# Routing by raw rows, maxima and 16-bit one-hots, and another order in block 1, in a two-layer decoder

### Which function is being tuned?

```python
for _ in range(2):                                     # layer 0
    z_norm = z * rsqrt(mean(z * z) + 1e-6) * norm_w
    scores = softmax(z_norm @ router_w)                # 2048 tokens x 8 experts
    top, idx = top_k(scores, 2)
    top = top / (sum(top) + 1e-9)
    z = z + sum_k top[k] * swiglu(z_norm, w1[idx[k]], w3[idx[k]], w2[idx[k]])
# layer 1: self-attention (causal softmax), linear cross-attention, then one
# mixture of 8 experts (top 2, biases) plus a shared expert of 512 hidden
```

### What does the change do?

Routing: the raw rows X are transposed instead of the normalised rows, and the logits come out by tokens (128 x 8 for each of 16 token tiles) with the norm's weight folded into the router's; the token's norm is multiplied in afterwards. ScalarE sums the squares and makes the normalised rows; `NORMW` is applied to the gathered rows in the tiles of layer 0. The two best experts come from maxima instead of from all pairs. The sums over earlier token tiles are done by 15 more matmuls instead of by a scan. The one-hots are compared in 16 bits with the token tile innermost. The loads and sums of the first pass of layer 0 move into the second routing, quarter by quarter. The scatter of tile j waits for tile j-2 to have landed instead of j-1. In block 1 the mask matmuls write half as many columns, and every engine's order of stages is another one.

```diff
 def max_masks(pe, g, b, n, half):
-        if n < KC:
+        if n < KC and not g.padded:
+            pe.matmul(R.strip(name, r).rearrange("p (e k) -> p e k", e=2)[:, :, P:S], g.IDENTB[:], g.HIDB[:].unsqueeze(1).broadcast_to([P, 2, P]),
+                      start=True, stop=False, skip_group_check=True)
+        elif n < KC:
...
 def route_tokens(nc, g, dram, layer, turn):
     def logits(pe, b):
-            last = pe.matmul(R.bank(("lg", b))[0:E, :], g.RW[:, c, :], g.ZNT[:, c, BT * P * b:BT * P * (b + 1)], start=(c == 0), stop=(c == KC - 1))
+        for t in range(BT * b, BT * (b + 1)):
+            for c in range(KC):
+                last = pe.matmul(R.bank(("lt",))[:, E * t:E * (t + 1)], g.ZNT[:, c, P * t:P * (t + 1)], w[:, c, :], start=(c == 0), stop=(c == KC - 1))
...
+    def top_two(dve, step):
+        order_of = order.unsqueeze(1).broadcast_to(each)
+        step(dve.scalar_tensor_tensor(g.RANK[:], g.LOGIT[:], 0.0, order_of, ALU.is_equal, ALU.mult))
+        step(dve.tensor_reduce(g.TOP[:], g.RANK[:], AX.X, ALU.max))
+        step(dve.tensor_tensor(g.CHOSEN[:, 0, :, :], g.RANK[:], spread(g.TOP[:]), ALU.is_equal))
+        step(dve.scalar_tensor_tensor(g.LEFT[:], g.CHOSEN[:, 0, :, :], -BIG, g.LOGIT[:], ALU.mult, ALU.add))
...
     def place_pairs(dve, step):
-        for n, by in enumerate((1, 2, 4, 8)):
-            dst = g.RUN[n % 2]
-            step(dve.tensor_copy(dst[:, 0:by, :], src[:, 0:by, :]))
-            step(dve.tensor_tensor(dst[:, by:NT, :], src[:, by:NT, :], src[:, 0:NT - by, :], ALU.add))
...
-            wide = [P, NT, P]
-            dve.tensor_tensor(g.OS[:, n, :, :], row_number.unsqueeze(1).broadcast_to(wide), g.PS[:, n, :].unsqueeze(2).broadcast_to(wide), ALU.is_equal).then_inc(g.onehot_ready, 1)
+            wide = [P, P, NT]
+            dve.tensor_tensor(g.OS[:, n, :, :], g.ROWN[:], g.PSH[:, n, :].unsqueeze(1).broadcast_to(wide), ALU.is_equal).then_inc(g.onehot_ready, 1)
...
     def count(pe):
+        for by in range(1, NT):
+            last = pe.matmul(bank[:, E * by:NT * E], g.TRIB[:, 1, :], both[:, 0:E * (NT - by)], start=False, stop=True, skip_group_check=True)
...
         def _(sp):
+            if turn:
+                token_loads(sp, g, 0)
...
         def _(act):
             for b in range(BLOCKS):
+                if turn:
+                    act.wait_ge(g.g_used, b + 1)
+                if layer == 0:
+                    for t in range(BT * b, BT * (b + 1)):
+                        last = act.activation(g.ZN[:, t, :], X[:, t, :], ACT.Square, scale=D ** -0.5, accum_out=g.SQ[:, t:t + 1])
+                    last.then_inc(g.squares_summed, 1)
...
+            if layer == 0:
+                for b in range(BLOCKS):
+                    act.wait_ge(g.rms_ready, (k - 1) * BLOCKS + b + 1)
+                    for t in range(BT * b, BT * (b + 1)):
+                        last = act.activation(g.ZN[:, t, :], X[:, t, :], ACT.Copy, scale=g.TRSTD[:, t:t + 1])
+                    last.then_inc(g.zn_ready, 1)
             act.wait_ge(g.logits_ready, k)
             act.activation(g.SCORE[:], g.LOGIT[:], ACT.Exp).then_inc(g.scores_exp, 1)
...
         def _(pe):
-            src = g.ZN if layer == 0 else X
             for b in range(BLOCKS):
-                if layer == 0:
-                    pe.wait_ge(g.zn_ready, (k - 1) * BLOCKS + b + 1)
+                if turn:
+                    pe.wait_ge(g.g_used, b + 1)
...
 def expert_tiles(nc, g, dram, out, layer, turn):
             def scatter(j):
-                if j:
-                    landed(j - 1)
+                if j >= 2:
+                    landed(j - 2)
...
             def rows(i, c):
-                act.activation(g.ROWS_T[:, c % 2, :, :].rearrange("p c t -> p (c t)"), T[c % 2][:, 0:D], ACT.Copy).then_inc(g.t_drained, 1)
+                if layer == 0:
+                    for n in range(KC):
+                        last = act.activation(g.ROWS_T[:, c % 2, n, :], T[c % 2][:, P * n:P * (n + 1)], ACT.Copy, scale=g.NORMW[:, n:n + 1])
+                    last.then_inc(g.t_drained, 1)
...
 def attention_block_1(nc, g, dram):
         def _(pe):
             for turn in range(NB + 5):
-                if b3 is not None:
-                    tokens_outputs(pe, g, ("OY", b3, 0), "sO", g.OTS)
-                if b4 is not None:
-                    linear_queries(b4)
+                if b1 is not None:
+                    projected(first_features, ("K", b1), g.W["k"])
+                if b0 is not None:
+                    transposed(pe, g, ("XT", b0), tiles(b0), g.IDENT)
+                if b1 is not None:
+                    projected(first_tokens, ("V", b1), g.W["v"])
...
```

More of the change, by code:

```diff
@@ L1221, in moe_layer @@
             with ExitStack() as buffers:
-                route_buffers(nc, g, buffers, layer)
+                route_buffers(nc, g, buffers, layer, turn)
                 route_tokens(nc, g, dram, layer, turn)
@@ L1227, in moe_layer, with route_buffers @@
             g.moe += 1
-def route_buffers(nc, g, scope, layer):
+def route_buffers(nc, g, scope, layer, turn):
     def ab(name, shape, dt=F32):
@@ L1310, in route_tokens, with spread @@
     R.phase(names, 1)
[L1311 to L1323, removed]
+    const = iter(np.cumsum([0, E * E, E, P, TILES, TILES, NT]))
+    at = next(const)
+    parts = []
+    for end in const:
+        parts.append(g.CONST[:, at:end])
+        at = end
+    upto, order, row_number, tile_number, spare_row, token = parts
+    upto = upto.rearrange("p (a b) -> p a b", a=E)
+    each, pairs = [P, NT, E], [P, 2, NT, E]
+    def spread(col):
+        return col.unsqueeze(2).broadcast_to(each)
     def logits(pe, b):
@@ L1327, in logits @@
             R.wait_drained(pe, ("zT", b, c))
-        settle(pe, g)
-        R.wait_free(pe, ("lg", b))
-        for c in range(KC):
-            last = pe.matmul(R.bank(("lg", b))[0:E, :], g.RW[:, c, :], g.ZNT[:, c, BT * P * b:BT * P * (b + 1)], start=(c == 0), stop=(c == KC - 1))
-        R.filled(last, ("lg", b))
+        if b == 0:
+            if layer == 0:
+                pe.wait_ge(g.rwn_ready, 1)
+            else:
+                pe.wait_ge(g.router_loaded, 8 * 16)
+            R.wait_free(pe, ("lt",))
@@ new lines, in logits, with copy_transposed @@
+        w = g.RWN if layer == 0 else g.RW
+        for t in range(BT * b, BT * (b + 1)):
+            for c in range(KC):
+                last = pe.matmul(R.bank(("lt",))[:, E * t:E * (t + 1)], g.ZNT[:, c, P * t:P * (t + 1)], w[:, c, :], start=(c == 0), stop=(c == KC - 1))
+        if b == BLOCKS - 1:
+            R.filled(last, ("lt",))
+    def copy_transposed(eng, b, c):
+        R.wait_full(eng, ("zT", b, c))
+        dst, src = g.ZNT[:, c, BT * P * b:BT * P * (b + 1)], R.bank(("zT", b, c))
+        R.drained(eng.activation(dst, src, ACT.Copy) if layer or turn or c == 0 else eng.tensor_copy(dst, src), ("zT", b, c))
@@ new lines, in chosen_sums, with gates @@
+    def chosen_sums(dve, step):
+        dve.wait_ge(g.scores_exp, k)
+        step(dve.tensor_reduce(g.TMAX[:], g.SCORE[:], AX.X, ALU.add))
+        step(dve.tensor_tensor(g.PAIRS[:], g.SCORE[:].unsqueeze(1).broadcast_to(pairs), g.CHOSEN[:], ALU.mult))
+        step(dve.tensor_reduce(g.SUMS[:], g.PAIRS[:], AX.X, ALU.add))
+    def gates(dve, step):
+        step(dve.reciprocal(g.TMAX[:], g.TMAX[:]))
+        for n in range(2):
+            step(dve.tensor_tensor(g.GATE[n][:], g.SUMS[:, n, :], g.TMAX[:], ALU.mult))
+        if layer == 0:
+            step(dve.tensor_tensor(g.TOP[:], g.GATE[0][:], g.GATE[1][:], ALU.add))
+            step(dve.tensor_scalar(g.TOP[:], g.TOP[:], 1e-9, None, ALU.add))
+            step(dve.reciprocal(g.TOP[:], g.TOP[:]))
+            for n in range(2):
+                step(dve.tensor_tensor(g.GATE[n][:], g.GATE[n][:], g.TOP[:], ALU.mult))
@@ L1357, in place_pairs @@
         yield
[L1358 to L1366, removed]
+        step(dve.tensor_tensor(g.UPTO[:], upto, g.TILE[:].unsqueeze(1).broadcast_to([P, E, E]), ALU.mult))
         yield
-        step(dve.tensor_tensor(g.PLACE[:], g.PLACE[:], g.TOTAL[:], ALU.subtract))
+        step(dve.tensor_reduce(g.CUM[:], g.UPTO[:], AX.X, ALU.add))
         yield
-        step(dve.tensor_tensor(g.TILE[:], cum[:], g.TILE[:], ALU.subtract))
+        step(dve.tensor_tensor(g.BASE[:], g.CUM[:], g.TILE[:], ALU.subtract))
         yield
-        step(dve.scalar_tensor_tensor(g.PLACE[:], g.TILE[:].unsqueeze(1).broadcast_to([P, NT, E]), float(P), g.PLACE[:], ALU.mult, ALU.add))
+        R.drained(dve.scalar_tensor_tensor(g.PLACE[:], g.BASE[:].unsqueeze(1).broadcast_to(each), float(P), bank[:, 0:NT * E].rearrange("p (t e) -> p t e", e=E), ALU.mult, ALU.add), ("count",))
         yield
[L1374 to L1378, removed]
+        R.wait_drained(dve, ("count",))
+        step(dve.tensor_tensor(g.PAIRS[:], g.PLACE[:].unsqueeze(1).broadcast_to(pairs), g.CHOSEN[:], ALU.mult))
+        yield
+        step(dve.tensor_reduce(g.PF[:], g.PAIRS[:], AX.X, ALU.add))
+        yield
```

(121 more changed lines are left out.)

384 lines of the change are left out of this document (164 added, 220 removed).

### Where does the old version spend its time?

How to read it: one execution, slowest core, us unless ns; L and a number is a source line. 1 busy time by engine, 2 the same in 40 slices (tenths; PEclk the granted TensorE clock), 3 DMA queues, 4 the chain that set the end, 5 groups by cost and what they waited for, 6 DMA issues and landing times. The chain is left out here.

```text
span 1586.0 us, 27705 instructions
## 1 busy us (share of the span) xinstructions
PE 1249.6 (79%) x10128; PEld 976.6 (62%) x10129; DVE 858.8 (54%) x1825; ACT 496.3 (31%) x873; POOL 475.8 (30%) x536
## 2 busy tenths in 40 slices
PE   4688989863399999135999990799999979989960
PEld 4445555531399999114999990567777735568750
DVE  5678988756633333554333326356777844434426
ACT  1447776521122222021222220334433321114420
POOL 2344555311233332022333321021321200036641
PEclk9979999986699999666999995899999989989985
DMA  6000000009011111313111103000000051012214
GB/s 208 15 2 1 2 2 2 2 22 358 24 48 48 50 46 34 116 53 99 50 48 48 46 30 113 14 8 8 8 8 15 1 195 64 1 40 76 79 60 162
DMA packets 47108, 87.44 MB, mean 55 GB/s; under 512 B 7257, under 2 KB 30706, under 8 KB 45746
## 3 DMA queue, kind: packets, MB, share of 16 engines
q1 hardware_dynamic: 33746, 50.99, 9.3%
q0 software_dynamic: 11408, 31.74, 6.4%
q10 hardware_dynamic: 1872, 3.57, 0.6%
HBM read 62.56 MB, written 23.72 MB: 54 GB/s over the span
## 5 line engine op out<-in xcount | busy, mean ns | idle before, releaser
L1914 PE MATMUL psum<-ROWS_T,PLACE_G 128*128 128x128 f32 x3120 | 373.5, 278 | 0.0
L1914 PEld LDWEIGHTS psum<-ROWS_T,PLACE_G 128*128 128x128 f32 x3120 | 363.7, 194 | 0.7
L1724 POOL DMA_INDIRECT results<-YS,SIDX x117 | 118.3, 1011 | 311.7 <-ACT YS L1796 268.1
L1834 DVE TENSOR_TENSOR HH<-psum,SLT 128x512 f32<-128x512 f32 x78 | 54.0, 692 | 266.0 <-PE psum L1914 266.0
L1717 POOL DMA_INDIRECT XS<-rows,IDX x117 | 122.5, 1047 | 248.4 <-POOLq L1474 200.9
L1926 PE MATMUL psum<-WB,HH 128*128 x780 | 187.5, 380 | 0.1
L1926 PEld LDWEIGHTS psum<-WB,HH 128*128 128x128 f32 x780 | 139.4, 191 | 14.6 <-issue 0.5
L1824 DVE COPY PLACE_G<-WA 128x2048 f32 (+1 forms) x117 | 123.3, 1056 | 30.8 <-issue 29.4
L434 DVE TENSOR_REDUCE MX<-psum 128x4 f32<-128x1024 f32 (+1 forms) x96 | 112.6, 1218 | 47.1 <-PE psum L258 39.8
L1796 ACT ACTIVATE YS<-psum 128x256 f32<-128x256 f32 x117 | 44.9, 384 | 263.9 <-PE psum L1926 262.7
L1774 ACT ACTIVATE ROWS_T<-psum 128x256 f32<-128x256 f32 x117 | 44.6, 381 | 117.8 <-PE psum L1901 117.3
(11 more groups left out here) (349 smaller groups left out, 2211.3 us busy)
## 6 DMA issues: line engine op xcount, KB each, us to landing
PLACE_G<-results SPq DMA_DIRECT2D x24, 512.0 KB, 4.9
WA<-in_wa SPq DMA_DIRECT2D x8, 1024.0 KB, 10.5
CT<-in_ctxT SPq DMA_DIRECT2D x16, 256.0 KB, 2.7
WB<-in_wb SPq DMA_DIRECT2D x8, 512.0 KB, 11.6
rows<-SHARED SPq DMA_DIRECT2D x8, 512.0 KB, 2.8
WA<-in_wa SPq DMA_DIRECT2D x8, 512.0 KB, 7.0
X<-in_x SPq DMA_DIRECT2D x8, 256.0 KB, 12.1
WB<-in_wb SPq DMA_DIRECT2D x8, 256.0 KB, 7.3
```

The costliest lines, as they stand in the source:

```text
L1724: pool.indirect_dma_start(g.y_dram, bass.IndirectOffsetOnAxis(ap=g.SIDX[:, j:j + 1], axis=0), g.YS[:, j % XSLOTS, :], None).then_inc(g.y_s ...
L1834: dve.tensor_tensor(g.HH[:, c % 2, :, :].rearrange("p f t -> p (f t)"), H3[c % 2][:, 0:FH], g.SLT[:, c % 2, :, :].rearrange("p f t -> p (f ...
L1914: last = pe.matmul(bank[:, P * f:P * (f + 1)], g.WCUR[:, c % 2, n, FH * half + P * f:FH * half + P * (f + 1)], g.ROWS_T[:, c % 2, n, :], s ...
```

### How fast was the old version?

| | us |
|---|---|
| median of 3 runs | 1586.24 (1585.68 to 1586.36) |
| profiled execution | 1587.85, of which the span is 1586.0 |
| TensorE matmul busy | 1249.6 (79%) |
| VectorE busy | 858.8 (54%) |
| ScalarE busy | 496.3 (31%) |
| GpSimd busy | 475.8 (30%) |

### What happened to the run time?

Faster: a run takes 4.6% less time than it did.

The changed kernel takes 1512.94 us (median of 4 runs, 1507.34 to 1516.47) against 1586.02 us for the kernel before: ratio 0.9536, 95% interval 0.9506 to 0.9566, or 73 us less. The profiled execution took 1512.28 us, of which the span is 1510.3 us.

The account below looks back on a forecast made before the run. Tensor work bounds most of the kernel; the change acts mainly in the three routings, where vector and scalar steps run one behind another. Gains 31 + 28 + 6 + 8 + 4 + 7 = 84 us give 1502 us, range 1478 to 1528.

Parts of the forecast that it names:

- First routing, forecast 28 us: First routing: the same steps would give about 35 us, but 15 MB of weights and rows cannot land before about 395.
- Second routing, forecast 31 us and 2 for its tail: Second routing: earlier logits and shorter vector steps, less an Exp wait, sum to 31 us; two layer 0 tails give 4 us.
- the logits come some 25 us sooner: Second routing: dropping token statistics, the wait for normalised rows and 512-column logit passes brings logits some 25 us earlier.
- The ten steps for the two best experts: Second routing: four or five comparisons of 1.2 us become ten steps of about 0.3 us.
- The wait of 3 us that I had put in for the exponential: Second routing, counted against the gain: Exp waits for sixteen row scalings on ScalarE, about 3 us.
- Third routing, forecast 6 us less: Third routing: vector steps hide behind shared matmuls, so only the smaller logit head gains, 6 us.
- the logit head shrinks: Third routing: the logit head is the only part that gets shorter, by 6 us.
- Tiles of layer 1, forecast 8 us: Scatters: mostly the last six scatters of layer 1 and its slow landings gain, 8 us.
- GpSimd's gather and scatter alone take nearly the 3.2 us of a cycle: Scatters: a landing-awaited cycle is 2.42 us plus 0.8 us of issue; GpSimd's gather and scatter issue alone takes nearly that.
- The tails of the two passes of layer 0, forecast at 4 us: Scatters: the ends of layer 0's two passes gain 4 us together.
- Block 1, forecast 7 us: Block 1: halved masks save about 7 us of matmul time at most; new orders unknown; 7 us counted.
- The strongest way to the other side: Block 1: new order makes TensorE wait some 12 us in each of eight turns, ending about 1598 us; slower: chance 0.04.

### Why was the prediction right, and where its terms were wrong?

The prediction was 1502 us with a range of 1478 to 1528, and the kernel took 1512.94: faster, inside the range, 11 us above the middle. The sum was 84 us; 73 were measured.

That the sum came so near the result is in part luck: by the traces the second and third routing gave 25.7 us less than forecast, and the tiles of layer 1 and block 1 gave 18.1 us more.

**The main cause.** Three parts give the 73 us, taken as steps from the kernel before to the changed one. The new routing alone, with everything else as before, took 1550.35 us: 36 us less. Adding block 1's new orders and masks gave another 9.5 us. Letting the scatter wait for the landing of the tile before last, not of the last one, gave 28 us: with this one wait put back the kernel took 1540.88 us. The largest part is the chain of steps between expert passes, where TensorE had hardly anything to do; its two routings in layer 0 became 26.3 and 20.6 us shorter.

**First routing, forecast 28 us, measured 26.3.** Right, also in its reason for not being more: 15 MB of weights and rows have to land. In the run with the scatter's wait put back the last index was ready at 386.43 and four gathers were issued, yet VectorE's first copy of weights came at 394.53 and the first expert matmul at 395.91. In the changed kernel the indices came at 391.34 and the first expert matmul at 397.21, so the weights are close behind.

**Second routing, forecast 31 us and 2 for its tail, measured 20.6.** The step that failed was that the logits come some 25 us sooner. Counted from the last matmul of the first pass they came 12 us sooner (53.8 to 41.8 us). Two things were left out; they make up some 9 of the missing 13 us, and the rest was not taken apart:

- The loads of the results moved behind the end of the stage, and this end costs time. In the changed kernel no instruction and no transfer runs from 618 to 624 us; at the very end of the kernel the same cost is seen alone, 5.35 us after GpSimd's last instruction. Before, the last landing that GpSimd waits for came 26 us before this stage ended, and the change of stage took 0.5 us. That GpSimd finishing last is what costs the time is read from these three ends; no run tested it by itself. With the first two quarters loaded ahead of the end, the second routing took 69.0 us instead of 73.9.
- The logits by tokens were made at the 1.2 GHz level. The forecast took this routing to run at that level before as well, from a window behind the logits (700 to 720 us); but in the old kernel the granted clock was 1.00 from 684.8 to 692.3, where the logits were made. In the changed kernel it was 0.50 throughout: 16 matmuls per block of 512 tokens take 3.42 us, and the last 32 of them, 6.83 us, stand on the path after the last sum. At the higher level, where 16 took 1.92 us, the last 8 transposes and 32 matmuls would take some 4 us less (an estimate from 1.92 us, and 1.95 and 1.07 us for 8 transposes at the two levels).

The vector steps from logits to indices went from 29.6 to 21.8 us. The ten steps for the two best experts did take 0.29 us each (but for the one named below), and the comparison of 2048 elements went from 2.29 to 1.22 us with all operands in 16 bits, as forecast. The Trainium skill, VectorE: DVE Perf Modes, section The perf-mode tier table (the rule you actually need), gives 1224 ns for a tensor_tensor of 2048 elements in bf16 and 2293 ns in fp32; the trace has the same for fp16. The wait of 3 us that I had put in for the exponential did not come: it was ready before the tenth step. In its place came 3.8 us that I had not seen: while GpSimd added the saved rows to X (651.2 to 660.5), two VectorE instructions with two SBUF inputs took 2.05 and 2.31 us instead of 0.29, and each ended within 0.2 us after the end of a GpSimd piece. With the additions left out they took 0.29 us and the second routing 71.1 us. The Trainium skill, SBUF — State Buffer, section Who interferes with whom, says that these two kinds contend and that the later one waits for the whole of the other; the trace agrees.

**Third routing, forecast 6 us less, measured 7.3 more.** The step that failed was that the logit head shrinks. It grew from 17.3 to 20.9 us. The head is bound by TensorE, and in the new form TensorE stayed at the 1.2 GHz level to its end. With the logits of this routing alone made as before, the head took 16.9 us, the routing 128.2 instead of 132.1, and the kernel 1509.31 us (its time alone is not clear of the spread). The price of the two forms is not the difference: for a block of 512 tokens it was 1.88 us before and 1.92 us in the new form where the clock was 1.00, and 3.57 and 3.42 us where it was 0.50. With the old form the clock was 1.00 for the last 9 us of the head; with the new form it was 0.50. The other 3.4 us come later, where TensorE is full: the matmuls on the one-hots went from 0.98 to 2.7 us with the one-hots read at a stride, there are fifteen more matmuls in the count, and the shared expert's 128 matmuls took 57.7 us instead of 55.9, the first 3.6 us of them still at the 1.2 GHz level. This division was only read from the traces.

**Tiles of layer 1, forecast 8 us, measured 20.6.** The step that failed was that GpSimd's gather and scatter alone take nearly the 3.2 us of a cycle. I had counted the 0.77 us between a landing and the next scatter as GpSimd's own work. It goes away with the wait: now the scatter follows the gather by 0.3 to 0.6 us, a pair takes 2.87 us in the mean, which is what TensorE needs per tile, and the chain of waits runs through TensorE for 99.6 us of the stage. So the stretch from the first expert matmul to the last took 114.4 us instead of 125.1, which the forecast had left out; the tail behind the last matmul, for which the 8 us stood, shrank by 9.9 us (13.9 to 4.0). With the wait put back the stage took 138.6 us again. The tails of the two passes of layer 0, forecast at 4 us, gave 4.9 (2.9 and 2.0 us by that run).

**Block 1, forecast 7 us, measured 12.5 in the trace.** The masks were sized rightly (4.6 us measured against 7 at most). With the masks at full width in the new orders block 1 took 281.2 us instead of 276.6. The orders, which I had valued at nothing, give the other 8; which of them do was not taken apart. The strongest way to the other side, that the new order makes TensorE wait 12 us in each turn, did not come about.

### What carries over to other kernels?

Between two stages in which TensorE is full, price every step of the chain in the clock that TensorE has there, and look for what becomes last at the end of a stage: here getting out of one took microseconds, and a transfer issued before the end hid most of them. A wait for a landing that seems to cost nothing because another engine "would need as long anyway" is to be tested with one transfer more in flight; here it was worth 28 us. Compare two forms of the same matmul at the same granted clock before you call one dearer, and then look at which clock each of them gets: here both cost the same at either level, and the routing whose logits came from matmuls of 512 columns was 3.9 us shorter because the clock rose during them.

### What did the runs show of the hardware that I had not expected?

- Leaving a stage after GpSimd's last work took 5.35 us at the end of the kernel and 6.7 us after the last landing of the first pass; with GpSimd long done it took 0.5 us.
- TensorE was busy in 20.06 of 20.90 us at the head of the third routing and its granted clock stayed at 0.51, the 1.2 GHz level, all the while, with transposes and matmuls of 8 columns; it rose some 3.6 us into the shared expert's matmuls of 512 columns. With matmuls of 512 columns in their place it was busy in 14.99 of 16.90 us, the clock rose to 1.00 right after the first four of them (3.5 us), and the clock of the stretch was 0.80. In the run with the new routing alone the 16 matmuls for the first block's logits took 1.92 us, in a window with a granted clock of 1.00 (2.4 GHz); the last 32 took 6.83 us at 0.50.
- The execution times of the changed kernel spread over 9 us (1507.34 to 1516.47), those of the kernel before beside it over 0.7 us; beside later experiments the kernel before spread over 6 us too (1586.30 to 1591.98). The profiled executions of the experiments began the first routing anywhere from 349.4 to 354.5 us, in code that is the same in all of them. Why was not looked into, but part of such differences is the granted clock. From the first transpose of the first routing to its last index the changed kernel took 40.0 us, and the same code 36.8 us in the run with the scatter's wait put back; there the clock was 0.84 from 353 to 358, and in the changed kernel 0.50 from 355.6 to 372.6.
